# V of block one first, four V staging tiles, later residual work and shared evictions in an attention and FFN kernel

### What does this kernel compute?

```python
def attention(x, Wq, Wk, Wv, Wfc):           # x: 16 x 2048 x 1024, 16 heads of 64
    Q, K, V = ((x @ W.T).reshape(b, s, 16, 64) for W in (Wq, Wk, Wv))
    scores = einsum('bshd,bstd->bsht', Q, K) / 8      # heads against heads of one token
    return einsum('bsht,bstd->bshd', softmax(scores), V).reshape(b, s, 1024) @ Wfc.T

def ffn(x, ...):
    gf = global_net(x.mean(axis=1, keepdims=True))    # three layers, gelu, sigmoid
    out = x
    for _ in range(3):
        tf = coupling_net(out)                        # 1024 -> 1024 -> 512 -> 256 -> 1
        c = 0.1 + adaptive_range * (0.7 * gf + 0.3 * tf - 0.5) * 2
        o_r, o_i, p_r, p_i = split(out, 4, axis=-1)
        out = out + c * concatenate([p_r, -p_i, -o_r, o_i], axis=-1)
    return out

x = layernorm(x + attention(x))
x = layernorm(x + ffn(x))
```

### Which lines change?

- In the first block the weights are loaded in the order V, Q, K; the dense order is V of block 0, Q, K, V of block 1, three chunks a slot in the first four slots. The stores of V of block 0 stand between the last weight loads on the same queue, and its gather right behind them.
- V of the later blocks goes through four staging tiles where there were two; attT holds two tiles of 128 tokens where it held four. The gather of V is issued at slot 3 of a block (before: slot 0).
- The weighted sum's eviction is ScalarE's in two slots of four, VectorE's in the others.
- VectorE does the first half of the residual of an FC tile at the end of the slot's softmax work, and the second half and the statistics a slot later. What hangs on them (1/sigma, the normalised x1, its token sums, the store) moves along by one to three slots; there are 148 slots.
- The masks' loads wait for six conversions; x blocks are loaded three slots later; of the six FFN weight loads issued by GpSimd at slot 128 three are issued at slot 132, and 1/sigma of that slot stands ahead of them.
- The final coefficients on GpSimd are computed by fewer instructions and drains (not shown).

```diff
@@ -26,8 +26,12 @@
 LAG_S = 12
 LAG_T = 14
 LAG_FC = 19
-XSLOT = {LAG_FC + 4 * j + (4 if j < NT - 2 else 2): j for j in range(NT)}
-NSLOT = 147
+XSLOT = {LAG_FC + 4 * j + (4 if j < NT - 2 else 3): j for j in range(NT)}
+
+AV_ACT = (0, 1)
+
+R0 = [3] * 4 + [2] * 10 + [0] * 2
+NSLOT = 148
 QKV_ORD = {0: 0, 1: 1, 2: 2, 4: 3, 5: 4, 6: 5, 8: 6, 9: 7, 10: 8, 12: 9, 13: 10, 14: 11}
 
 DENSE = []
@@ -51,8 +55,8 @@
             add_dense("FC", j, 0, t)
             add_dense("FC", j, 1, t)
         elif r == 0:
-            for ch in (2 * p, 2 * p + 1):
-                add_dense("QKVV"[ch // 8], ch // 24, ch % 8, t)
+            for ch in range(sum(R0[:p]), sum(R0[:p + 1])):
+                add_dense("VQKV"[ch // 8], ch // 24, ch % 8, t)
         elif r < NB and p in QKV_ORD:
             for ch in (2 * QKV_ORD[p], 2 * QKV_ORD[p] + 1):
                 if ch < 16:
@@ -128,7 +132,7 @@
     QX = at("QX", 8192, BF16, 98304)
     KX = at("KX", 8192, BF16, 114688)
     V2 = [at("V2%d" % i, 4160, BF16, 131072 + 8320 * i) for i in range(2)]
-    attT = at("attT", 4096, BF16, 164096)
+    attT = at("attT", 2048, BF16, 164096)
     Pe = [at("Pe%d" % i, 512, BF16, 172288 + 1024 * i) for i in range(2)]
     Pn = [at("Pn%d" % i, 512, BF16, 174336 + 1024 * i) for i in range(3)]
     PT = [at("PT%d" % i, 512, BF16, 177408 + 1024 * i) for i in range(2)]
@@ -140,7 +144,7 @@
     sT_ = [at("s%d" % i, 1024, F32, 188672 + 4096 * i) for i in range(2)]
     x1b = [at("x1b%d" % i, 1024, BF16, 196864 + 2048 * i) for i in range(2)]
     x1T = [at("x1T%d" % i, 1024, BF16, 200960 + 2048 * i) for i in range(2)]
-    Vs = [at("Vs%d" % i, 1024, BF16, 205056 + 2048 * i) for i in range(2)]
+    Vs = [at("Vs%d" % i, 1024, BF16, o) for i, o in enumerate((205056, 207104, 168192, 170240))]
 
     Vp = [at("Vp%d" % i, 1024, BF16, o) for i, o in enumerate(
         [164096 + 2048 * i for i in range(4)] + [188672 + 2048 * i for i in range(4)])]
@@ -316,16 +320,16 @@
                 if kind == "Z" and a == 0:
                     te.wait_ge(sWN, 1)
             if a == 0 and kind in "QK" and c % 2 == 0:
-                te.wait_ge(sCV, (3 if kind == "Q" else 7) + c // 2)
+                te.wait_ge(sCV, (7 if kind == "Q" else 11) + c // 2)
             if a == 0 and kind == "V":
-                te.wait_ge(sCV, 12 + 2 * (c % 2))
+                te.wait_ge(sCV, 4 + 2 * (c % 2))
             out = DB[BANK[i]][:, :]
             for k in range(8):
                 if kind == "V":
                     l = bass.AP(xT[a % 2], k * 512 + c // 2, [[4096, 128], [4, 128]])
                     r = wv[:, k * 1024 + (c % 2) * 512: k * 1024 + (c % 2) * 512 + 512]
                 elif kind == "FC":
-                    l = attT[:, (a % 4) * 1024 + k * 128: (a % 4) * 1024 + k * 128 + 128]
+                    l = attT[:, (a % 2) * 1024 + k * 128: (a % 2) * 1024 + k * 128 + 128]
                     r = wfc[:, k * 1024 + c * 512: k * 1024 + c * 512 + 512]
                 else:
                     if kind == "Z" and k < 4:
@@ -515,9 +519,9 @@
             a.wait_ge(sDN, i + 1)
             if kind == "V":
                 v = 4 * b + c // 2
-                if v >= 10:
-                    a.wait_ge(dVs[v % 2], 16 * (v // 2 - 2))
-                dst = Vp[v] if v < 8 else Vs[v % 2]
+                if v >= 8:
+                    a.wait_ge(dVs[v % 4], 16 * (b - 1))
+                dst = Vp[v] if v < 8 else Vs[v % 4]
                 a.activation(dst[:, (c % 2) * 512: (c % 2) * 512 + 512], src, AF.Copy).then_inc(sEV, 1)
             elif kind == "Q":
                 if c == 0 and b >= 1:
@@ -545,6 +549,17 @@
                 a.wait_ge(sAV, u - 1)
             a.activation(PT[u % 2][:, :], TBh[:, 0:512], AF.Copy).then_inc(sPT, 1)
 
+        def evict_av(u):
+            j = u // 4
+            a.wait_ge(sAV, u + 1)
+            if u % 4 == 0 and j >= 2:
+                a.wait_ge(sDN, IDX[("FC", j - 2, 1)] + 1)
+            a.activation(bass.AP(attT, (j % 2) * 1024 + (u % 4) * 32, [[2048, 64], [8, 4], [128, 8], [1, 8]]),
+                         bass.AP(AVB, 0, [[512, 64], [128, 4], [8, 8], [1, 8]]), AF.Copy).then_inc(sAVe, 1)
+            a.activation(bass.AP(attT, 64 * 2048 + (j % 2) * 1024 + (u % 4) * 32,
+                                 [[2048, 64], [8, 4], [128, 8], [1, 8]]),
+                         bass.AP(AVB, 64, [[512, 64], [128, 4], [8, 8], [1, 8]]), AF.Copy).then_inc(sAVo, 1)
+
         def evict_x1(j):
             a.wait_ge(sX, j + 1)
             if j >= 2:
@@ -640,13 +655,17 @@
                 exps(u)
             if t in XSLOT and t < NSLOT - 4:
                 evict_x1(XSLOT[t])
-            for i in d:
+            for i in d[:1]:
                 evict(i)
-            if t == NSLOT - 5:
+            if 0 <= ut < NU and (t - LAG_FC) % 4 in AV_ACT:
+                evict_av(ut)
+            for i in d[1:]:
+                evict(i)
+            if t == NSLOT - 6:
                 a.wait_ge(dPK, 16)
                 for k in range(8):
                     gelu_first(0, k)
-            if t == NSLOT - 3:
+            if t == NSLOT - 4:
                 evict(N_ATT_DENSE)
             if t in XSLOT and t >= NSLOT - 4:
                 evict_x1(XSLOT[t])
@@ -894,7 +913,7 @@
             if i < 2:
                 v.tensor_copy(xT[0][:, i * 2048:(i + 1) * 2048], F0[i % 4][:, :]).then_inc(sCV, 1)
             else:
-                w = (wq, wk, wv)[(i - 2) // 4]
+                w = (wv, wq, wk)[(i - 2) // 4]
                 v.tensor_copy(bass.AP(w, (i - 2) % 4 * 256, [[8192, 128], [1024, 8], [1, 256]]),
                               F0[i % 4][:, :].rearrange("p (k c) -> p k c", k=8)).then_inc(sCV, 1)
 
@@ -905,25 +924,30 @@
         v.tensor_scalar(cc[:, 2:3], pk[:, 22:23], 0.7, None, ALU.mult)
         v.tensor_scalar(cc[:, 3:4], pk[:, 22:23], 0.3, None, ALU.mult).then_inc(sCO, 1)
 
+        late = []
         for t in range(NSLOT):
             u, ut = t - LAG_S, t - LAG_T
             fc = SLOT_D[t] if (SLOT_D[t] and DENSE[SLOT_D[t][0]][0] == "FC") else []
             if 0 <= u < NU:
                 negmax(u)
+            if 0 <= u - 1 < NU:
+                normalise(u - 1)
+            for i in late[1:]:
+                residual(i)
+            if late:
+                statistics(DENSE[late[0]][1])
             for i in fc[:1]:
                 residual(i)
-            if 0 <= u - 1 < NU:
-                normalise(u - 1)
-            if 0 <= ut < NU:
-                evict_av(ut)
-            for i in fc[1:]:
-                residual(i)
-            if fc:
-                statistics(DENSE[fc[0]][1])
-            jx = t - LAG_FC - 1
+            late = fc
+            jx = t - LAG_FC - 2
             if jx >= 0 and jx % 4 == 0 and jx // 4 < NT:
                 x1_bf(jx // 4)
-            if t - 1 in XSLOT:
+            if 0 <= ut < NU and (t - LAG_FC) % 4 not in AV_ACT:
+                evict_av(ut)
+            jr = t - LAG_FC - 7
+            if jr >= 0 and jr % 4 == 0 and jr // 4 < NT - 2:
+                token_sum(jr // 4)
+            if t - 1 in XSLOT and XSLOT[t - 1] >= NT - 2:
                 token_sum(XSLOT[t - 1])
             if t == 119:
                 v.wait_ge(dW1, 16)
@@ -989,7 +1013,7 @@
             if b == 1:
                 g.wait_ge(sCV, 14)
             if b == 2:
-                g.wait_ge(sDN, IDX[("V", 0, 7)] + 1)
+                g.wait_ge(sDN, IDX[("K", 0, 7)] + 1)
             if b >= 3:
                 g.wait_ge(sDN, IDX[("K", b - 2, 7)] + 1)
             g.dma_start(xT[b % 2][:, :], dxT.ap()[b]).then_inc(dXT[b % 2], 16)
...
+        g.wait_ge(sCV, 6)
         g.dma_start(QX[64:72, :], dmu.ap()).then_inc(dMK, 16)
         g.dma_start(KX[64:72, :], dmw.ap()).then_inc(dMK, 16)
         g.dma_start(ident[:, :], did.ap()).then_inc(dID, 16)
@@ -1091,21 +1116,22 @@
         g.dma_start(wfc[:, :], dwfc.ap()).then_inc(dWF, 16)
 
         for t in range(NSLOT):
-            if t % 16 == 13 and t // 16 + 2 < NB:
-                load_x(t // 16 + 2)
+            if t % 16 == 0 and 2 <= t // 16 + 1 < NB:
+                load_x(t // 16 + 1)
             if t == 52:
                 g.dma_start(w1[:, :], dw1.ap()).then_inc(dW1, 16)
+            jf = t - LAG_FC - 1
+            if jf >= 0 and jf % 4 == 0 and jf // 4 < NT:
+                rstd(jf // 4)
             if t == 128:
                 g.wait_ge(sDN, IDX[("K", NB - 1, 7)] + 1)
                 g.dma_start(w2[:, :], dw2.ap()).then_inc(dW2, 16)
                 g.dma_start(w3[:, :], dw3.ap()).then_inc(dW2, 16)
                 g.dma_start(w4[:, :], dw4.ap()).then_inc(dW2, 16)
+            if t == 132:
                 g.dma_start(gw1[:, :], dgw1.ap()).then_inc(dW2, 16)
                 g.dma_start(gw2[:, :], dgw2.ap()).then_inc(dW2, 16)
                 g.dma_start(gw3[:, :], dgw3.ap()).then_inc(dW2, 16)
-            jf = t - LAG_FC
-            if jf >= 0 and jf % 4 == 0 and jf // 4 < NT:
-                rstd(jf // 4)
         for n in range(NB):
             coefficients(n)
```

(91 more changed lines are left out.)

### What does the profiler show before the change?

One profiled execution on the slowest core, in us unless ns is written; L12 is line 12 of the kernel. 1 busy time (PEld: TensorE's weight loads), 2 busy tenths in 40 slices (PEclk: granted clock), 3 DMA queues, 4 the chain that ended last, 5 costly groups with the idle time before them and its releaser, 6 DMA issues.

```text
span 1200.3 us, 22081 instructions; the slowest of 8 cores (1181.6 to 1200.3 us)
## 1 busy us (share of the span) xinstructions
PE 1043.0 (87%) x5936; PEld 512.7 (43%) x5936; DVE 746.9 (62%) x1359; ACT 733.0 (61%) x1938; POOL 164.1 (14%) x385
## 2 busy tenths in 40 slices
PE   2774998999999999899999769999999999999852
PEld 0332554555555555455554434444444444444320
DVE  1311676776777777667778664746666575747495
ACT  0222665656656666466666554758676767776755
POOL 0000000000000000000001001041505040405063
PEclk9977999999999999899999879999999999999976
DMA  9998876676876764756737422030515151422225
GB/s 216 266 159 117 147 159 112 162 158 135 177 142 151 172 132 98 148 134 151 163 102 171 120 74 62 1 89 5 152 43 153 38 140 59 118 72 71 71 106 193
DMA packets 212900, 148.24 MB, mean 123 GB/s; under 512 B 132759, under 2 KB 190359, under 8 KB 211102
## 3 DMA queue, kind: packets, MB, share of 16 engines
q1 hardware_dynamic: 210414, 132.25, 45.6%
q0 software_dynamic: 2368, 14.58, 6.7%
HBM read 94.23 MB, written 50.37 MB: 120 GB/s over the span
## 4 chain that ended last, share of the span: by engine, by line
PE 48%; DVE 17%; issue 15%; DMA 13%; ACT 4%; DVEq 1%; SPq 1%; POOL 0%; ACTq 0%; POOLq 0%
PE D L338 31%; DMA v_scr<-Vs 5%; PE S L360 5%; DVE tmp L843 3%; PE AV L360 2%; PE T L360 2%; DVE Z L860 2%; PE T L268 2%; PE AV L283 2%; DMA v_scr<-Vp 2%; DVE st L807 2%; DVE s L801 2%; DMA F<-wk 1%; DVE Pn L777 1%; DMA F<-xT 1%
## 5 line engine op out<-in xcount | busy, mean ns | idle before, releaser
L508 ACT ACTIVATE Pe<-S,nm 128x128 bf16<-128x128 f32 x512 | 182.4, 377 | 117.5 <-DVE nm L767 116.6
L338 PE MATMUL D<-xT,w 128*128 128x512 bf16 x768 | 186.9, 383 | 0.6
L338 PE MATMUL D<-xT,wq 128*128 128x512 bf16 x512 | 123.5, 387 | 23.8 <-DVE wq L898 23.8
L360 PE MATMUL S<-h,w 128*128 128x512 bf16 x384 | 116.7, 386 | 23.8 <-ACT h L572 23.6
L338 PE MATMUL D<-wv,xT 128*128 128x512 bf16 x512 | 124.4, 390 | 10.7 <-DVE wv L898 10.7
L338 PE MATMUL D<-wfc,attT 128*128 128x512 bf16 x512 | 130.3, 401 | 1.1 <-DVE attT L788 1.1
L767 DVE TENSOR_REDUCE nm<-S 128x4 f32<-128x512 f32 x128 | 88.2, 689 | 62.1 <-PE S L255 61.3
L338 PE MATMUL D<-xT,wk 128*128 128x512 bf16 x512 | 119.8, 378 | 3.5 <-DVE wk L898 3.5
L546 ACT ACTIVATE PT<-T 128x512 bf16<-128x512 bf16 x128 | 78.1, 610 | 60.6 <-PE T L268 60.3
L338 PEld LDWEIGHTS D<-xT,w 128*128 128x128 bf16 x768 | 74.7, 98 | 92.0 <-issue 6.4
L508 ACT ACTIVATION_READ_ACCUMULATOR Pe<-S,nm 128x1 f32 x512 | 109.9, 215 | 0.0
(11 more groups left out here) (138 smaller groups left out, 1739.3 us busy)
## 6 DMA issues: line engine op xcount, KB each, us to landing
xr<-xr SPq DMA_DIRECT2D x32, 512.0 KB, 6.0
s_scr<-s SPq DMA_DIRECT2D x32, 512.0 KB, 3.9
sL<-s_scr SPq DMA_DIRECT2D x28, 512.0 KB, 4.9
out<-oT SPq DMA_DIRECT2D x28, 384.0 KB, 4.3
QX<-Qs SPq DMA_DIRECT2D x32, 256.0 KB, 4.1
V<-v_scr SPq DMA_DIRECT2D x128, 64.0 KB
x_scr<-x1T SPq DMA_DIRECT2D x32, 256.0 KB, 5.5
xT<-x_scr SPq DMA_DIRECT2D x32, 256.0 KB, 4.4
```

What stands on the lines that cost most here:

```text
L338: mm = te.matmul(out, l, r, start=(k == 0), stop=(k == 7))
L360: mm = te.matmul(L2B[m][:, :], w2[:, k * 512 + m * 128: k * 512 + m * 128 + 128], h1[q % 2][:, k * 512:(k + 1) * 512], start=(k == 0), sto ...
L508: ins = a.activation(Pe[u % 2][:, g * 128:(g + 1) * 128], S[u % 2][:, g * 128:(g + 1) * 128], AF.Exp, bias=nm[:, j:j + 1], scale=1.0, accu ...
```

### How long did it take before?

| what | value |
|---|---|
| time, median of 3 runs | 1202.13 us (1197.24 to 1212.41) |
| the profiled execution's own time | 1201.87 us |
| its span, on the slowest core (core 1) | 1200.3 us; the cores 1181.6 to 1200.3 us |
| busy TensorE / VectorE / ScalarE / GpSimd | 87% / 62% / 61% / 14% of the span |
| TensorE clock granted, mean of core 1 | 0.954 of full speed |
| loading and first block | 0 to about 120 us |
| steady attention slots | about 150 to 660 us |
| last slots and passage to the FFN | about 660 to 740 us |

### What happened to the run time?

The edit saved 4.9% of the run time.

The changed kernel takes 1144.15 us (median of 4 runs, 1143.47 to 1147.28) against 1203.7 us for the kernel before in the same comparison: ratio 0.9506, 95% interval 0.9442 to 0.957. The profiled span of the slowest core fell from 1200.3 to 1141.6 us, by 58.7 us.

The account below looks back on a forecast made before the run. TensorE was taken to bound the steady slots and starve around the first weighted sum and in the last slots. Terms 12 + 20 + 5 + 6 + 1 = 44 us of 1202; another core may set the end: 1163 us, range 1143 to 1186.

Parts of the forecast that it names:

- FC order: Steady slots: waits for Pn, 9.3 us, shrink as VectorE spreads FC work and hands over half the evictions; together 5 us.
- Shared eviction: Steady slots: VectorE hands half the evictions to ScalarE, whose order gets longer; counted within the same 5 us as the FC work.
- the prediction's rival: V's small stores delay the last weights, ScalarE waiting for the weighted sum delays each slot; about 1210 us; slower: chance 0.04.
- Staging: Steady slots: four V tiles remove most of ScalarE's 25.5 us wait in five places; 15 us, plus about 5 us for clock.
- clock term: Steady slots: about 5 us for the clock that dips after each pause, counted beside the 15 us of staging waits.
- Start: First weighted sum: with V first, TensorE's 17.6 us wait for the first gather of V should go; 12 us counted.
- the collision: Start: output projection's weights come earlier and compete with x of block 1 and rearranging of K; 12 of 17.6 us counted.
- Last slots: Last slots, 18 of 80 us idle: less VectorE work per slot and 1/sigma ahead of DMA issues return about 6 us.
- Coefficients: End of the kernel: the shorter coefficients give about 1 us.

### Why was the prediction right in its direction and wrong in its parts?

The forecast was 1163 us (1143 to 1186) and faster; measured were 1144.15 us, 59.5 us less than before, near the fast end of the range. The main cause: VectorE no longer does the second half of the residual and the statistics of an FC tile ahead of the next unit's row maximum. With the old order of this work alone put back the kernel took 1181.5 us, by ratio (0.9747 instead of 0.9506) 29.0 us more, nearly all of it in the steady slots, from unit 8 to unit 112 of the 128 units of 32 tokens (470.0 against 440.8 us). The second cause is the four V staging tiles: with two tiles alone put back it took 1168.15 us, 15.0 us more by ratio. By trace the two make 44.9 us of the 45.1 us by which the steady slots shrank (medians of the eight cores); that they add up was not tried.

- **FC order: the mechanism was named, its size was the largest miss.** The prediction counted 5 us for VectorE's lighter and spread work, from the 9.3 us in which TensorE waited for Pn, the normalised softmax weights. Measured were 29 us. It priced the wrong row. With the old order back, TensorE's waits for Pn from 120 to 600 us are 0.9 us; what comes back is ScalarE's wait for the row maximum, 46.2 us in 30 places, and behind it TensorE's for PT, the transposed weights, 20.8 us. Before the change ScalarE waited 87.2 us in 51 places for the row maximum, a row that the prediction did not use. Nor were the 31 idle of 510 us a ceiling, since busy time shrinks with the pauses: for the same matmuls of the steady slots, at a granted clock of 1.00 in both, TensorE was busy 449.0 of 470.1 us with the old order back and 441.0 of 442.5 us without it (slowest cores). The clock is the smaller part. Before the change the slowest core was busy 464.5 us in these slots, and the lower clock level, half of the full clock, cost at most 9.3 us of it (an estimate: half of the 18.6 us busy at that level); another core, at 1.00 throughout, took 485.7 us, where the median was 485.9 us.
- **Shared eviction: credited jointly, worth nothing there.** The prediction let half the evictions on ScalarE share in those 5 us. With all of them back on VectorE the steady slots took 440.8 us (median), as in the changed kernel; only the last slots lost 3.7 us. TensorE, busy 438.5 of 440 us, sets those slots, and neither engine's spare time matters. With the old FC order put back as well they took 466.9 us, against 470.0 us with that order and the shared eviction: there it cost 3.1 us, the direction of the prediction's rival, in which ScalarE, waiting in order for the weighted sum, delays each slot.
- **Staging: right in its waits, its clock term not shown.** 15 us for the waits and about 5 us for the clock were counted. With two tiles 15.0 us came back in all, with renewed waits of ScalarE for the store of V (22.6 us on the profiled core). In that run the mean granted clock of the steady slots was 0.99 on seven cores and 1.00 on the eighth, which took 456.7 us, as long as the median (456.5 us).
- **Start: wrong in sign.** 12 us of gain were counted; unit 8 came 9.8 us later (151.2 against 141.4 us, slowest cores). The wait of 17.6 us for the gather of V did go. But the loads of the output projection's weights and the next x, freed 20 us earlier by that gather, collided with the rearranging of K, and TensorE waited 25.2 us for it. The prediction named the collision and charged 5.6 us for it together with the later last weights. It did not price that K, which the first scores need, now stands behind V: on the slowest cores its rearranging was issued from 91.1 us on, before from 67.3 us. With those loads held until K was rearranged, the wait fell to 9.5 us, unit 8 came at 132.8 us, 6.3 us earlier than before the change (139.1 us, medians), and the time fell to 1131.25 us (ratio 0.9343).
- **Last slots: right in direction, 6 us counted, 16.4 us measured** (10.4 us in the last 15 units, 6.0 us from there to the first tanh). The prediction saw that 1/sigma stood behind the DMA issues but not how much hung on it: with all six issues at slot 128 again, the last 15 units took 67.2 us in place of 55.0 us (67.9 us before the change, medians), since a drain inside 1/sigma ended only when the loads had landed. What gave the 6.0 us after the last unit was not tried.
- **Coefficients: 1 us counted**, 1.6 us less from the first tanh to the end; that they did it was not tried.

That the total came near is in part luck: a start that was 22 us too hopeful (+9.8 where -12 was counted) hid most of the 25 us that the steady slots gave beyond the forecast (50.5 on the slowest cores, for 15 + 5 + 5).

### What carries over to other kernels?

In a software pipeline, look for work on an in-order engine that stands ahead of the short operation which starts the next unit, and move it behind that operation: no work was taken away, only the order changed, and it gave 29 us. Price such a wait by every engine that passes it on, and do not take a busy time as the floor: here TensorE's fell from 449.0 to 441.0 us in the steady slots, at a clock of 1.00 in both, when the pauses went. When a wait at the start is taken away, ask what else was held back by it: here two loads that nobody needed yet came 20 us earlier and cost 19.6 us.

### What was not expected of the hardware?

After six loads issued by GpSimd, a drain in the next small calculation ended some 11.5 us late: the instruction behind it began at 640.44 us, some 0.4 us after the last of those loads had landed (618.72 + 21.3 us); with three issues at a time, landed by then, the pause was 0.42 us. In the kernel before it was 5.20 us, again ending at 674.28 us when the last load, issued at 656.40 us, had taken 17.5 us to land. One load is enough. In the changed kernel a single load, issued at 274.83 us and landed at 295.76 us, held the drain too:

```profile
274.83 0.62 POOL L1122 DMA_DIRECT2D w<-w  x1
291.14 0.22 POOL L1023 TENSOR_SCALAR vt<-ag 128x1 f32<-128x1 f32 x1 [15.70 <-DVE ag L829]
295.94 0.57 POOL L1025 TENSOR_TENSOR rs<-vt,mhalf 128x1 f32<-128x1 f32 x1 [4.58 <-issue]
```

In the traces of all eight kernels, 2048 such calculations, none went past its drain with a load of GpSimd still under way, and each of the 55 pauses over 1 us ended 0.17 to 0.39 us after the last landing. So the drain held until the loads had landed wherever the two met; a run without the drain was not tried.
